# Contraction rows filled to full height, and short groups of extra identity matmuls, in a ViT block kernel on eight cores

### Which function is being tuned?

```python
pooled = x.reshape(Bb, Cc, n, K, n, K).sum(axis=(3, 5))
out = jnp.einsum('bcij,ce->bije', pooled, channel_weights)
...
h = h + _L0_attn_ref(_layernorm(h, axis=-1), ...)   # 12 heads of 16, causal
h = h + _L0_ffn_ref(_layernorm(h, axis=-1), ...)    # the second stage:
# router softmax, top 2 of 8 rank-16 experts added to Wqkv, then 12 heads of 16, not causal
```

### What was edited?

Three things are done. Operands that held fewer rows than their strip, or than 128, are cleared with zeros and the matmuls now read 32 or 128 rows. Seven steps of identity matmuls are added, heat_up (12 of them, image 0) and heat_a to heat_f (3 each, images 0, 1 and 2); no step reads what they write, but each takes a PSUM bank. The lists of all engines (PLAN, with other numbers for every step) and the PSUM banks (SLOTS) are new.

```diff
+    "heat_up": (2110,),
+    "heat_a": (1936, 4720, 6510, None, None, None, None, None),
+    "heat_b": (3447, 5523, 7010, None, None, None, None, None),
+    "heat_c": (3655, 5832, 8784, None, None, None, None, None),
+    "heat_d": (4508, 7238, 10220, None, None, None, None, None),
+    "heat_e": (5146, 7777, 11250, None, None, None, None, None),
+    "heat_f": (5390, 8181, 11867, None, None, None, None, None),
...
+HEAT_UP, HEAT = 12, 3
...
+                make(pool.memset(p1[0][64:128], 0.0))
...
-                    ins = pe.matmul(place(step, i)[0:k1 - k0, SL * x:SL * x + T], key(i, h, KR)[:, k0:k1], query(i, h, KR)[:, queries:T],
+                    ins = pe.matmul(place(step, i)[0:k1 - k0, SL * x:SL * x + T], key(i, h, 128)[:, k0:k1], query(i, h, 128)[:, queries:T],
...
-                        pe.matmul(banks_of[:, j, pitch * x:pitch * x + nk], ptn[i % 2][RG * j:RG * j + NQ, q0:q1],
-                                  keys[i % 2][RG * j:RG * j + NQ, t, 0:nk], start=(x == 0), stop=False)
+                        pe.matmul(banks_of[:, j, pitch * x:pitch * x + nk], ptn[i % 2][RG * j:RG * j + RG, q0:q1],
+                                  keys[i % 2][RG * j:RG * j + RG, t, 0:nk], start=(x == 0), stop=False)
...
-                        rows = slice(RG * j, RG * j + NQ + HT)
+                        rows = slice(RG * j, RG * j + RG)
...
-                                        va[n][0:T1, 1, n * (4 * t + j), :], p1[n][0:T1, 4 * t + j, :], start=False, stop=True)
+                                        va[n][:, 1, n * (4 * t + j), :], p1[n][:, 4 * t + j, :], start=False, stop=True)
...
+                if step[:5] == "heat_":
+
+                    claim(i, step)
+                    for n in range(HEAT_UP if step == "heat_up" else HEAT):
+                        ins = pe.matmul(place(step, i)[:, 0:128], ident[:], ident[:], start=True, stop=True)
+                    ins.then_inc(pe_done, 1)
...
-                    pe.matmul(place("gram", i)[0:C + 1, 0:T], gram_w[:], pt[i % PT_DEPTH][0:C + 1, 0:T], start=True, stop=True).then_inc(pe_done, 1)
+                    pe.matmul(place("gram", i)[0:C + 1, 0:T], gram_w[:], pt[i % PT_DEPTH][:, 0:T], start=True, stop=True).then_inc(pe_done, 1)
...
-                        pe.matmul(place("out1", i)[:, SL * tt:SL * tt + D], pt[i % PT_DEPTH][0:NQ, tok], h0_w[0:NQ, :], start=True, stop=False)
+                        pe.matmul(place("out1", i)[:, SL * tt:SL * tt + D], pt[i % PT_DEPTH][:, tok], h0_w[:, :], start=True, stop=False)
...
+                elif step == "stack_pads":
+
+                    for tile in stack:
+                        ins = dve.memset(tile[GR:128].rearrange("p j m t -> p (j m t)"), 0.0)
+                    ins.then_inc(dve_done, 1)
+                elif step == "tails":
+
+                    dve.wait_ge(pe_done, at(0, "turn_q", "turn_k", "turn_v", "turn_b"))
+                    dve.memset(p1[1][64:128].rearrange("p h q -> p (h q)"), 0.0).then_inc(dve_done, 1)
```

More of the change, by code:

```diff
@@ L43 @@
         "max2_4", "max2_5", "max_high2", "max_low2", "den2", "newton_a2", "newton_b2", "heads2", "result",
-        "centre", "cen_turned",
+        "centre", "cen_turned", "stack_pads", "tails",
     ),
@@ L56 @@
         "out2", "cen_turn", "cen_gram", "fold", "side_turn", "fold_scores", "fold_values", "turn_q", "turn_k", "turn_v", "turn_b", "turn_p",
-        "turn_r",
+        "turn_r", "heat_up", "heat_a", "heat_b", "heat_c", "heat_d", "heat_e", "heat_f",
     ),
@@ L64 @@
 PLAN = {
[12 rows of a table removed]
[L77 to L84, removed]
@@ L85 @@
-    "spread": (2723, 4824, 6792, 8051, 10218, 11696, 14765, 17041),
-    "scaled": (2821, 4922, 6892, 8127, 10397, 11834, 15093, 17110),
[27 rows of a table removed]
[L114 to L139, removed]
[52 rows of a table removed]
-    "result": (16452, 18963, 21855, 24469, 27277, 31552, 32282, 32927),
-    "store": (16536, 19028, 21920, 24534, 27342, 31617, 32347, 32992),
[12 rows of a table added]
@@ new lines @@
+    "pooled": (1562, 4369, 5693, 6580, 7847, 9821, 9960, 10637),
+    "heat_up": (2110,),
[5 more added lines that the diff above has]
+    "heat_f": (5390, 8181, 11867, None, None, None, None, None),
+    "pooled_rows": (1844, 4531, 5855, 6742, 8009, 9983, 10122, 10799),
@@ new lines @@
+    "gram": (2615, 4790, 5902, 6883, 8137, 10176, 13261, 14249),
+    "prod": (2682, 4857, 5970, 7099, 8207, 10243, 13465, 14563),
+    "var": (2858, 5101, 6465, 7732, 8348, 10592, 14034, 14674),
+    "variance": (3045, 5169, 6542, 7906, 8416, 10794, 14157, 15029),
+    "deviation1": (3109, 5284, 6706, 8146, 8490, 10819, 14182, 15054),
+    "deviation_cols": (3191, 5402, 6824, 8244, 8687, 10910, 14544, 15145),
+    "spread": (3217, 5460, 6927, 8308, 10552, 11985, 14599, 20063),
+    "scaled": (3280, 5551, 7136, 8371, 10757, 12170, 14679, 20480),
[27 rows of a table added]
@@ new lines @@
+    "hidden": (6420, 9379, 13161, 15905, 19431, 20540, 24692, 26953),
+    "stats": (6478, 9437, 13219, 16009, 19498, 20598, 24750, 27050),
+    "moments": (6658, 9508, 13382, 16117, 19739, 20834, 24821, 27121),
+    "token_var": (6692, 9633, 13428, 16151, 19845, 20868, 24855, 27155),
+    "deviation2": (6781, 9924, 13453, 16176, 19870, 20893, 24880, 27180),
+    "normal": (6863, 10016, 13535, 16309, 20117, 20975, 25046, 27276),
+    "xt": (6967, 10099, 13875, 16759, 20477, 23243, 26212, 28146),
@@ new lines @@
+    "xt_high": (7033, 10165, 14034, 16825, 20591, 23377, 26295, 28218),
+    "xt_low": (7072, 10204, 13995, 16864, 20630, 23500, 26334, 28257),
+    "route": (7140, 10290, 14080, 16921, 20729, 23581, 26380, 28303),
+    "routed": (7261, 10411, 14224, 17042, 21148, 23707, 26541, 28424),
+    "rmax": (7321, 10462, 14371, 17093, 21199, 23924, 26592, 28475),
+    "rsub": (7347, 10488, 14427, 17119, 21225, 24022, 26618, 28501),
+    "rexp": (7373, 10514, 14773, 17213, 21292, 24048, 26669, 28527),
+    "rsum": (7496, 10545, 14814, 17244, 21323, 24237, 26700, 28558),
@@ new lines @@
+    "rinv": (7522, 10571, 15513, 17270, 21349, 24314, 26726, 28584),
+    "rprob": (7548, 10812, 15539, 17296, 21375, 24431, 26752, 28610),
+    "rtop": (7574, 10838, 15565, 17322, 21401, 24457, 26778, 28636),
+    "ridx": (7607, 10871, 15598, 17355, 21434, 24490, 26811, 28727),
+    "ridxf": (7653, 10929, 15644, 17401, 21480, 24536, 26857, 28773),
+    "rpick": (7679, 10955, 15742, 17427, 21506, 24562, 26883, 28799),
+    "rcomb": (7775, 11051, 15910, 17523, 21602, 24658, 26979, 28895),
+    "weighted": (7924, 11243, 16073, 17550, 21629, 24685, 27006, 28922),
@@ L194 @@
+    "hwt": (8263, 11636, 16228, 17689, 21800, 25140, 27057, 28974),
+    "hwt_rows": (8331, 11768, 16335, 17821, 21907, 25272, 27295, 29138),
+    "weight_rows": (8371, 11729, 16296, 17782, 21868, 25233, 27256, 29099),
[52 rows of a table added]
+    "result": (16251, 20059, 24256, 26235, 28669, 31095, 32530, 34061),
+    "store": (16316, 20124, 24321, 26395, 28734, 31160, 32595, 34126),
     "max_ones2": (503,),
     "masks": (0,),
[L196 to L199, removed]
@@ L200 @@
-    "weights_a": (933,),
-    "weights_b": (510,),
-    "weights_c": (329,),
-    "weights_d": (1290,),
-    "centre": (1135,),
-    "cen_turn": (1229,),
-    "cen_turned": (1273,),
-    "cen_gram": (1305,),
-    "gram_rows": (1349,),
-    "fold": (1326,),
-    "folded": (1728,),
-    "side_turn": (1802,),
-    "sides": (1930,),
-    "fold_scores": (2075,),
-    "fold_values": (2798,),
-    "scores_fold": (2195,),
-    "values_fold": (3016,),
-    "turn_q": (2993,),
-    "turned_q": (3151,),
-    "turn_k": (3254,),
@@ L220 @@
-    "turned_k": (3348,),
-    "turn_v": (2588,),
-    "turned_v": (2746,),
-    "turn_b": (1975,),
-    "turned_b": (2098,),
-    "spaced_b": (1818,),
-    "spaced_p": (3611,),
-    "turn_p": (3670,),
-    "turned_p": (3797,),
-    "turn_r": (3128,),
-    "turned_r": (3231,),
+    "weight_pads": (0,),
+    "pads": (219,),
+    "load_cen": (367,),
+    "load_wa": (129,),
+    "weights_a": (534,),
+    "weights_b": (848,),
+    "weights_c": (491,),
+    "weights_d": (248,),
+    "centre": (1721,),
@@ new lines @@
+    "stack_pads": (0,),
+    "tails": (4446,),
+    "cen_turn": (1821,),
+    "cen_turned": (1865,),
+    "cen_gram": (2066,),
+    "gram_rows": (2110,),
+    "fold": (2659,),
+    "folded": (2881,),
+    "side_turn": (3003,),
+    "sides": (3123,),
+    "fold_scores": (3360,),
+    "fold_values": (3257,),
+    "scores_fold": (3470,),
+    "values_fold": (3383,),
+    "turn_q": (3615,),
+    "turned_q": (3708,),
+    "turn_k": (4207,),
+    "turned_k": (4270,),
+    "turn_v": (4295,),
+    "turned_v": (4397,),
@@ L231 @@
+    "turn_b": (2903,),
+    "turned_b": (3026,),
+    "spaced_b": (2307,),
+    "spaced_p": (1648,),
+    "turn_p": (1842,),
+    "turned_p": (1959,),
+    "turn_r": (4247,),
+    "turned_r": (4350,),
 }
@@ L237 @@
 SLOTS = {
-    "pooled": (10, 17, 12, 17, 10, 15, 11, 11),
-    "gram": (17, 10, 17, 17, 17, 17, 12, 11),
-    "var": (17, 10, 17, 10, 17, 17, 11, 11),
```

(68 more changed lines are left out.)

### What did one profiled run look like?

One profiled execution on the slowest core, in us unless ns is written; L12 is line 12 of the kernel. 1 busy time (PEld: TensorE's weight loads), 2 busy tenths in 40 slices (PEclk: granted clock), 3 DMA queues, 4 the chain that ended last, 5 costly groups with the idle time before them and its releaser, 6 DMA issues.

```text
span 385.5 us, 7765 instructions; the slowest of 8 cores (366.4 to 385.5 us)
## 1 busy us (share of the span) xinstructions
PE 339.1 (88%) x3022; PEld 258.5 (67%) x3022; DVE 227.0 (59%) x471; ACT 172.7 (45%) x288; POOL 82.7 (21%) x119
## 2 busy tenths in 40 slices
PE   0689889899999999999999899799899988597864
PEld 0267566667677677877778778578678777476753
DVE  6424564575554366466668745896577669166522
ACT  2835122112120334333744754836765862727740
POOL 7312365365363321211010210002000201100000
PEclk9999999999999996799999999999999999958985
DMA  7999655639221120077000735001600242660001
GB/s 202 208 196 245 179 159 161 168 103 232 74 85 30 55 85 1 19 132 138 0 3 6 145 74 95 2 3 44 117 2 17 63 81 64 123 117 0 2 16 31
DMA packets 18167, 33.49 MB, mean 87 GB/s; under 512 B 2751, under 2 KB 15252, under 8 KB 18132
## 3 DMA queue, kind: packets, MB, share of 16 engines
q1 hardware_dynamic: 18132, 33.01, 37.1%
HBM read 28.15 MB, written 4.84 MB: 86 GB/s over the span
## 4 chain that ended last, share of the span: by engine, by line
PE 74%; ACT 10%; DVE 5%; DMA 4%; issue 3%; POOL 1%; SPq 1%; DVEq 0%; POOLq 0%; ACTq 0%
PE banks L1165 7%; PE banks L1090 6%; PE banks L829 6%; PE banks L865 6%; PE banks L844 5%; PE banks L1009 4%; PE banks L833 4%; PE banks L1050 4%; PE banks L1041 4%; PE banks L868 3%; PE banks L849 3%; DMA xs<-in_x_dram 3%; PE banks L817 3%; PE banks L1088 3%; PE banks L923 2%
## 5 line engine op out<-in xcount | busy, mean ns | idle before, releaser
L1419 DVE TENSOR_REDUCE part<-xs 112x14 f32<-112x896 f32 (+1 forms) x24 | 31.3, 1309 | 12.3 <-DMA xs<-in_x_dram 9.5
L865 PE MATMUL banks<-p,va 128*32 128x197 f32 x384 | 29.3, 388 | 3.5 <-DVE den L1644 1.6
L1177 ACT ACTIVATE taken<-banks 128x591 f32<-128x591 f32 x16 | 10.6, 663 | 42.1 <-PE banks L868 40.7
L829 PE MATMUL banks<-keys,ptn 14*69 14x197 f32 (+1 forms) x384 | 27.2, 406 | 1.9 <-ACT stack L1177 1.5
L817 PE MATMUL banks<-stack 96*69 96x197 bf16 (+1 forms) x192 | 24.6, 265 | 3.9 <-DMA stack<-kept 1.0
L804 PE MATMUL banks<-stack 104*69 104x197 bf16 (+1 forms) x192 | 22.4, 250 | 6.4 <-ACT stack L1177 2.5
L1090 PE MATMUL banks<-w_values,o_t 128*128 128x192 f32 x96 | 25.7, 417 | 0.0
L767 POOL TENSOR_TENSOR rstd<-rstd,minus_half 128x2 f32<-128x2 f32 x8 | 5.6, 706 | 91.7 <-DVE rstd L1573 91.7
L844 PE MATMUL banks<-ptm,keys 17*69 17x69 f32 (+1 forms) x384 | 23.2, 361 | 2.1 <-ACT p L1292 1.7
L804 PEld LDWEIGHTS banks<-stack 104*69 104x69 bf16 (+1 forms) x192 | 16.3, 106 | 10.7 <-ACT stack L1177 3.3
L817 PEld LDWEIGHTS banks<-stack 96*69 96x69 bf16 (+1 forms) x192 | 17.4, 112 | 8.9 <-ACT p L1344 1.7
(11 more groups left out here) (225 smaller groups left out, 774.0 us busy)
## 6 DMA issues: line engine op xcount, KB each, us to landing
xs<-in_x_dram SPq DMA_DIRECT2D x24, 784.0 KB, 7.8
stack<-kept SPq DMA_DIRECT2D x64, 73.9 KB, 4.0
kept<-pieces SPq DMA_DIRECT2D x24, 147.8 KB, 3.2
stack<-kept SPq DMA_DIRECT2D x16, 147.8 KB, 4.1
out_dram<-y SPq DMA_DIRECT2D x8, 96.0 KB
p<-in_L_ffn_Wqkv_dram SPq DMA_DIRECT2D x1, 432.0 KB
out_dram<-y SPq DMA_DIRECT2D x8, 51.8 KB
p<-in_L_attn_w_attn_dram SPq DMA_DIRECT2D x1, 288.0 KB
```

The lines of the kernel that those rows point to most:

```text
L829: pe.matmul(banks_of[:, j, pitch * x:pitch * x + nk], ptn[i % 2][RG * j:RG * j + NQ, q0:q1], keys[i % 2][RG * j:RG * j + NQ, t, 0:nk], sta ...
L865: pe.matmul(place(step, i)[32 * j:32 * j + 32, SL * t:SL * t + T], va[n][:, 0, n * (4 * t + j), :], p0[n][:, 4 * t + j, :], start=True, st ...
L1177: act.activation(dst, src, ACT.Copy, scale=scale).then_inc(act_done, 1)
L1419: return dve.tensor_reduce(part[i % 2][:, t, :], x_buffer(i, t)[:, 0:rows * IMG].rearrange("p (r j w) -> p j r w", r=rows, w=P), AX.XY, AL ...
```

### What were the times without the change?

| | before |
|---|---|
| time, median of 3 runs | 387.98 us (386.43 to 391.21) |
| profiled execution: time, and span of its slowest core (core 5) | 387.24 us, 385.5 us |
| spans of cores 0 to 7, us | 383.2, 381.7, 381.6, 366.4, 382.2, 385.5, 385.2, 384.3 |
| mean granted TensorE clock, cores 0 to 7 | 0.909, 0.830, 0.822, 0.865, 0.859, 0.953, 0.909, 0.899 |
| TensorE matmul busy, core 5 | 339.1 us, 88% of the span, 3022 matmuls |
| VectorE, ScalarE, GpSimd busy, core 5 | 59%, 45%, 21% |
| TensorE's share of the chain that ended last | 74% |

### What happened to the run time?

Change in run time: -4.8%.

| | before | after |
|---|---|---|
| time, median of 4 runs each | 387.21 us (386.13 to 391.21) | 370.61 us (366.16 to 371.01) |
| ratio, 95% interval | | 0.952 (0.940 to 0.964): faster |
| profiled execution, and span of its slowest core | 387.24 us, 385.5 us | 370.74 us, 367.9 us |
| spans of the eight cores | 366.4 to 385.5 us | 353.6 to 367.9 us |
| matmul busy on the slowest core | 339.1 us | 304.2 us |

The account below looks back on a forecast made before the run. The prediction took TensorE, at a granted clock of 0.50, to bound the kernel from about 60 to 155 us. Its sum was 388 - 36 (clock) + 14 (identity products) = 366 us, range 350 to 398.

Parts of the forecast that it names:

- What bounds the early stretch: From about 60 to 155 us TensorE bounds the kernel, core 3 busy 9.7 to 10 of every 10 us at clock 0.50.
- the clock's worth: Core 3, back at full clock some 26 us before core 5, ends 19 us earlier: about 0.7 us per us.
- The saving of 36 us: Early stretch: with the clock at 1.00 from 60 us on, 95 us at 551 to 343 shrink by 36.
- The fill is nearly free: TensorE matmuls: one over 69 rows takes 365 ns, about as long as one over 128 rows.
- The identity products cost 14 us: 66 products at 317 ns are 21 us; image 0's 30 cost perhaps 3, the 36 of images 1 and 2 cost 11.
- image 0's share: 30 identity products, where TensorE has some 17 us of gaps in its first 60, cost perhaps 3 us.
- The other side, 404 us: Clock falls between short groups; products only add 14 to 20 us, about 404 us; slower by over 2% had chance 0.30.

### Why was the prediction right?

The time lies where it was forecast: 366 us, with 350 to 398, against 370.61 us measured. The main cause of the gain is that matmuls read their full height, zeros among it, and TensorE's granted clock then stays up in a stretch in which it had been near half: from 60 to 140 us it was 0.54 to 0.62 before and 0.88 to 1.00 after (cores whose record reaches back far enough). With that fill alone, in the old order and without the added products, the kernel took 364.72 us (0.942 of before). With the fill alone taken out of the changed kernel it took 408.14 us.

- **What bounds the early stretch** (TensorE from about 60 to 155 us, at half clock): right. Image 0's result came 20.8 us earlier and nothing was gained behind it. The half clock was not unbroken, though: on the core that it was read from, the clock was 0.84 from 60 to 70 us and 0.62 on the mean of 60 to 140. The forecast took the clock's worth from one core that had come back to full clock 26 us before another and ended 19 us sooner. After the change the cores differ in the same way: one with a clock of 0.57 from 36 to 56 us and 0.88 from 60 to 140 ended at 367.9 us, one with 1.00 and 0.98 at 353.6.
- **The saving of 36 us, by a clock of 1.00 from 60 us on:** the right size on the whole, but not from that stretch alone, and by a clock that is not quite what was said. In the new order the fill is worth 37 to 40 us (the zeros written in either case), in the old one 23, the writing of the zeros paid from it. Of the 37 to 40 us, 26 to 27 are gained up to image 0's result on the slowest cores (218.0 to 192.1 us without the products, 218.5 to 191.5 with them) and 13 to 14 behind it, where the forecast counted nothing: there the clock of the narrow rows in the new order was lower too (0.88 to 0.94 from 160 to 330 us, with the fill 0.99 to 1.00). The clock did not hold at 1.00: on the slowest core of the changed kernel the value product took 435 ns in the early stretch, against 535 before and 334 at full clock.
- **The fill is nearly free:** right for TensorE. At full clock the 14-row product took 343 ns, and with 32 rows 344. The Trainium skill, "TensorE: Matmul & The Clock Gate", section "Why this matters for your kernels", says that one product over 32 rows takes as long as one over 128. No run here has that pair; the value product's second tile, 330 ns over 69 rows and 330 over 128, points the same way. The forecast had no term for writing the zeros: 8 us of VectorE, which in the changed kernel are a part of why the first matmul starts at 23.9 instead of 12.2 us.
- **The identity products cost 14 us:** this term was mis-sized. They were busy for 23.8 us on the slowest core (21 forecast), but their net is nil within the noise: cut to one column each, the kernel took 369.55 us against 370.61. Without them the slowest core's value product took 535 ns in the early stretch, with them 435; they used up what they gave. The price was less well founded than it looks: the row that it came from is of transposes, which leave one record each, where an added product leaves two; and of the 17 us of gaps that were to hide image 0's share, 12.2 lay ahead of the first matmul.
- **What was left out:** that the new lists, with the zeros written early in them, cost anything. With old rows and the products cut, they took 409.20 us, 21.65 more than the 387.55 of the kernel before that was run beside them. How much of it is the zeros was not measured; most of it lies behind image 0's result, long after they are written. The measured sum, taken in this order, is 387.55 + 21.65 for lists and zeros - 39.65 for the rows read + 1.06 for the products = 370.61 us. That the forecast came so near is in part luck: 14 us for products that cost nothing stood in for most of a loss that it did not see.
- **The other side, 404 us, with the clock low between the products:** 408.14 us were measured once the rows were narrow again, and the clock was low between the products there (0.67 to 0.76 from 60 to 140 us). But the price was not theirs: with the products cut as well the kernel took 409.20 us, so they added nothing, and the loss came with the new lists and their zeros. The nearness of the number is luck; the fill is what kept the changed kernel from it.

The forecast said that added work would lift the clock, counted the fill as free, and let its other side turn on the short groups of products alone; which of the two additions does it, it did not say. The runs settle that: the fill. The Trainium skill, in the same section of that page, advises to keep TensorE busy without long gaps for full throughput. By that rule a core that is busy throughout has the full clock, and products in the gaps are the cure; the runs differ. Before, a core was busy for 10.00 of 10 us from 80 to 90 us at a clock of 0.50, and with the products but narrow rows one was busy for 76.25 of 80 us at 0.67.

### What carries over to other kernels?

Where matmuls are short of rows and the granted clock sits at half although TensorE is busy, reading full strips or all 128 rows over zeros costs no matmul time and can be tried alone, ahead of adding products that nobody reads. Write the zeros where no engine's first work waits for them. When a change comes with a new order of work, run the order by itself: here a gain of nearly 40 us hid a loss of 21.7 from the new lists and the zeros written early in them.

### What did the runs show of the hardware?

- A fully busy TensorE can stay at 1.2 GHz for long: 10.00 of 10 us busy at 0.50, from 80 to 90 us on one core of the kernel before, and the same from 110 to 120. Rows of zeros alone were enough to change that: in the old order they brought the clock of 60 to 140 us from 0.54 to 0.62 up to 0.81 to 0.88 (cores whose record reaches back far enough).
- A product at half clock does not take twice as long: the value product took 535 ns before 140 us and 334 after 160 us on one core, a factor of 1.6 from start to end. Counted as busy time for each record (7.9 us for 72 and 15.2 us for 240, 110 and 63 ns) the factor is 1.7. That 535 ns is the time at half clock is seen on the core whose clock was 0.50 or 0.51 from 100 to 130 us:

```profile
L865 PE MATMUL banks<-p,va 128*32 128x197 f32 x20 | 2.3, 535 | 0.0
```

- Eight cores with one program ended from 353.6 to 367.9 us after the change. Two of them did nearly the same work up to 36 us; then one fell to a clock of 0.57 for 20 us and the other stayed at 1.00. The two cores with the lowest mean clock, 0.932, ended last, so here the end of the kernel was set by the cores that fell. Why one core falls and another does not, the traces do not show.
- The gains of the two halves of the fill do not add: 3.0% for the strips and 5.0% for the products brought to 128 rows alone, 5.8% together. Up to image 0's result both gain; behind it only the products brought to 128 rows do (164.2 to 165.5 us to the last result over the cores, against 164.8 to 171.9 before and 167.5 to 172.9 with the strips). What in them does it was not separated.
